# Moving the count-matrix sums, a code addition, a copy and a group of state products in a two-layer language-model kernel

**Trace summary.** The page is one execution under the profiler, slowest core; times in us unless marked ns, Lnnn a source line. Parts: engine busy times, 40 slices in busy tenths (PEclk is TensorE's granted clock), DMA queues, the critical chain, the costliest instruction groups (busy, mean ns, idle before and its releaser), DMA issues. The chain is left out here.

```text
span 702.2 us, 13972 instructions
## 1 busy us (share of the span) xinstructions
PE 498.6 (71%) x3870; PEld 406.8 (58%) x3871; DVE 392.8 (56%) x1491; ACT 354.3 (50%) x991; POOL 284.0 (40%) x461
## 2 busy tenths in 40 slices
PE   5678884656756866787878786325189999999940
PEld 1636674325643446566666675312079999999940
DVE  4235545678998789946665857544024434434315
ACT  3124441687687886346776554300046566556520
POOL 2522351444433334331321266757415445455440
PEclk9557887676895577999999988656689999999985
DMA  7400000000000000023000011113277777777319
GB/s 247 131 1 2 2 2 2 0 1 1 1 1 2 0 1 2 0 91 151 1 1 1 5 40 35 47 43 113 76 183 207 206 207 203 210 200 203 95 50 309
DMA packets 44144, 53.97 MB, mean 77 GB/s; under 512 B 9950, under 2 KB 28643, under 8 KB 43836
## 3 DMA queue, kind: packets, MB, share of 16 engines
q1 hardware_dynamic: 38332, 44.28, 22.1%
q0 software_dynamic: 4608, 8.54, 3.5%
q10 hardware_dynamic: 1152, 0.54, 0.3%
HBM read 41.56 MB, written 12.81 MB: 77 GB/s over the span
## 5 line engine op out<-in xcount | busy, mean ns | idle before, releaser
L1980 POOL DMA_INDIRECT ys_rows<-yo,dest x80 | 78.7, 984 | 99.8 <-POOLq L1977 65.3
L2061 ACT ACTIVATE hid<-acc,w1b 128x128 f32<-128x128 f32 x320 | 87.1, 383 | 56.6 <-ACTq L2058 56.6
L2113 PE MATMUL acc<-w_all,hid 128*128 x640 | 85.0, 281 | 2.5 <-PEq L2110 1.6
L2102 PE MATMUL acc<-xT,w1b 128*128 128x128 f32 x640 | 80.2, 280 | 1.8 <-PEq L2098 1.7
L2113 PEld LDWEIGHTS acc<-w_all,hid 128*128 128x128 f32 x640 | 77.5, 191 | 6.8 <-issue 4.6
L1314 ACT ACTIVATE signs<-act,neg_t 128x512 bf16<-128x512 f32 (+1 forms) x108 | 68.9, 640 | 21.1 <-POOL neg_t L1208 13.0
L2102 PEld LDWEIGHTS acc<-xT,w1b 128*128 128x128 f32 x640 | 76.3, 195 | 3.2 <-issue 3.1
L683 POOL DMA_INDIRECT xs_rows<-xr,posi x64 | 64.4, 1006 | 27.8 <-issue 17.9
L1935 DVE COPY xT<-acc 128x256 f32<-128x256 f32 x40 | 17.0, 425 | 82.2 <-DVEq L1934 82.2
L1597 PE MATMUL acc<-ident,kept 128*128 128x128 f32 x120 | 24.8, 381 | 31.2 <-DVEq L941 20.6
L1597 PEld LDWEIGHTS acc<-ident,kept 128*128 128x128 f32 x120 | 20.7, 200 | 34.2 <-DVEq L941 22.1
(11 more groups left out here) (321 smaller groups left out, 1217.7 us busy)
## 6 DMA issues: line engine op xcount, KB each, us to landing
w1b<-in_w1b SPq DMA_DIRECT2D x80, 258.0 KB
xg<-xs_rows SPq DMA_DIRECT2D x80, 66.0 KB
w_all<-in_w SPq DMA_DIRECT2D x1, 4096.0 KB, 13.3
w_all<-ys_rows SPq DMA_DIRECT2D x16, 256.0 KB, 5.6
code_r<-in_ids SPq DMA_DIRECT2D x1, 2048.0 KB, 8.3
out<-h SPq DMA_DIRECT2D x16, 128.0 KB, 3.7
ys_rows<-yo,dest POOLq DMA_INDIRECT x80
xs_rows<-xr,posi POOLq DMA_INDIRECT x64, 2.3
```

Source lines behind the costliest of these rows:

```text
L1980: nc.gpsimd.indirect_dma_start(ys_dram[:, :], bass.IndirectOffsetOnAxis(dest[:, m, n:n + 1], 0), yo[:, m, n, :], None, bounds_check=TOPK * ...
L2061: m = nc.scalar.activation(hid[:, at, c, :], acc[:, at, c * P:(c + 1) * P], ACT.Gelu, bias=w1b[:, n, FF + c:FF + c + 1])
L2102: t = nc.tensor.matmul(acc[:, at, c * P:(c + 1) * P], w1b[:, n, c * P:(c + 1) * P], xT[:, at, :], start=True, stop=True)
L2113: t = nc.tensor.matmul(acc[:, at, 0:P], hid[:, at, c, :], w2_all[:, bass.ds(row // REGION, 1), c, :].rearrange("p a c -> p (a c)"), start= ...
```

**Starting point.**

- median of three runs: 700.49 us
- profiled execution, its own time: 704.72 us
- its span in the trace: 702.2 us
- granted TensorE clock, mean: 0.823
- busy: PE / DVE / ACT / POOL: 71% / 56% / 50% / 40%
- first block ends, feed-forward part begins: about 116.7 us
- unit 0's last threshold written: 139.42 us
- ScalarE waits for the fourth group's transposed rows: 1.00 us, at 148.35 us
- last unit's product (PE, 2.94 us) begins: 305.55 us
- second group's states begin on PE: 310.49 us

**Task.**

```python
emb  = concat([emb_table[ids], stft(onehot(ids)) @ proj_w + proj_b])
h    = emb + attention(layernorm(emb))          # layer 0, 8 heads, pairs of rows swapped
a    = gelu(layernorm(h) @ in_patterns.T);  a = keep_top(a, 64)
p    = gelu(a @ process_w.T);  w = softmax(keep_top(p, 128)) @ process_values
o    = gelu(w @ output_w.T);   h = h + keep_top(o, 64) @ output_patterns
q, k, v, g = projections(layernorm(h))          # layer 1
for chunk i of 64 rows:                          # running sums of the gated q
    Q[i] = cumsum(g * q) + (last + retrieve(k[i], history) if i else 0)
out  = h + softmax(wedge(rope(norm(Q))) @ wedge(rope(norm(k))).T, sink) @ [v, v_null]
out  = out + mixture_of_experts(layernorm(out))  # 16 experts, 2 of them for each token
```

**Modification.**

- `hot_l` and the five `row_sums` are computed in the first block: the one-hot rows on VectorE while TensorE spreads the embeddings, the products in banks 1 to 6, which are free there, the copies of `sums` on ScalarE. `run_sum` is loaded with the codes and cast by ScalarE.
- The addition of the frame number to the 128x4096 codes, and the ten small `code_n` operations, go from GpSimd to VectorE.
- The copy of `gram` comes behind the marking of unit 2.
- In the last unit `states(1)` and `kind_spread(1)` stand between TensorE's transposes and its products, and ScalarE's `expand_spots(1)`, `expand_sums(1)` and `value_rows(1)` come earlier.

```diff
@@ -160,12 +160,17 @@
...
 
+        sums = sb("sums", [P, 4 * len(SPOTS), P], bf16)
+        s_sp, s_sc2 = sem("sums_psum"), sem("sums_ready")
+        s_hl, s_rh, s_cr = sem("hot_rows_ready"), sem("run_ready"), sem("codes_ready")
+
         early = ctx.enter_context(ExitStack())
...
         with ExitStack() as ph:
+            hot_l = sb("hot_l", [P, 4 * len(SPOTS), P], bf16, ph)
             ids_c = sb("ids_c", [P, B], i32, ph)
...
@@ -205,7 +210,7 @@
...
                 "attn_placed", "attn_added"))
-            GROUPS, STEPS0, REST = 4, PAIRS // 2, 29
+            GROUPS, STEPS0, REST = 4, PAIRS // 2, 28
             ended = [(s_zero, 7), (s_zv, 4), (s_hot, 1), (s_hotk, 1), (s_spec, 6), (s_sq, 6), (s_sum, 1), (s_mag, 1), (s_enc, 1), (s_encs, 1),
...
@@ -231,14 +236,14 @@
...
                                      (frame_r[:, :], a["frame_no"].partition_broadcast(P)), (spot_row[:, :], a["spot_row"]),
-                                     (row_no[:, :], a["row_no"].partition_broadcast(P))):
+                                     (row_no[:, :], a["row_no"].partition_broadcast(P)), (run_sum[:, :], a["run_sum"])):
                         sp.dma_start(dst, src).then_inc(s_load["codes"], 16)
...
                             (vnull_rows[:, :], a["v_null"].partition_broadcast(P)), (cos_t[:, :], a["cos"]),
-                            (sin_t[:, :], a["sin"]), (run_sum[:, :], a["run_sum"]), (causal[:, :], a["causal"]),
+                            (sin_t[:, :], a["sin"]), (causal[:, :], a["causal"]),
                             (r_w[:, :], a["r_w"]), (rb_rows[:, :], a["r_b"].partition_broadcast(P)),
...
@@ -265,10 +270,8 @@
...
 
-                    pool.wait_ge(s_load["codes"], 16 * 4)
-                    link(pool, s_pchain, g_.tensor_tensor(code_r[:, :, :], code_r[:, :, :],
-                                                          frame_r[:, :].unsqueeze(1).to_broadcast([P, B, P]), ALU.add))
                     norm_power(pool, 0, 3)
+                    pool.wait_ge(s_cr, 1)
                     for b in range(1, GROUPS):
...
@@ -277,15 +280,11 @@
...
                     pool.sem_inc(s_pchain, -len(SPOTS))
-                    pool.wait_ge(s_hotk, 1)
-                    for n, (j, t) in enumerate(SPOTS):
-                        g_.tensor_scalar(code_n[:, n, :], code_c[:, :].rearrange("p (g j) -> p g j", j=8)[:, :, j],
-                                         float(KINDS * j - P * t), 1.0, ALU.add, ALU.mult).then_inc(s_pchain, 1)
                     pool.wait_ge(s_load["weights"], 16 * REST)
-                    for half, full in ((run_h, run_sum), (causal_h, causal), (ident_h, ident), (tri_h, tri), (ones_h, ones)):
+                    for half, full in ((causal_h, causal), (ident_h, ident), (tri_h, tri), (ones_h, ones)):
                         g_.tensor_copy(half[:, :], full[:, :]).then_inc(s_pchain, 1)
-                    pool.wait_ge(s_pchain, len(SPOTS) + 5)
-                    pool.sem_inc(s_pchain, -(len(SPOTS) + 5))
+                    pool.wait_ge(s_pchain, 4)
+                    pool.sem_inc(s_pchain, -4)
 
...
@@ -334,6 +333,10 @@
...
                                         bank[6][:, 0:n * P], ALU.add).then_inc(s_hda, 1)
+
+                    def hot_rows(n):
+                        v.tensor_tensor(hot_l[:, 4 * n:4 * n + 8, :], code_n[:, n:n + 2, :].rearrange("p n g -> p (n g)").unsqueeze(2).to_broadcast([P, 8, P]),
+                                        row_no[:, :].unsqueeze(1).to_broadcast([P, 8, P]), ALU.is_equal).then_inc(s_hl, 1)
 
...
@@ -355,9 +358,18 @@
...
                     dve.sem_inc(s_chain, -GROUPS)
+                    for n, (j, t) in enumerate(SPOTS):
+                        v.tensor_scalar(code_n[:, n, :], code_c[:, :].rearrange("p (g j) -> p g j", j=8)[:, :, j],
+                                        float(KINDS * j - P * t), None, ALU.add).then_inc(s_chain, 1)
+                    dve.wait_ge(s_chain, len(SPOTS))
+                    dve.sem_inc(s_chain, -len(SPOTS))
+                    dve.wait_ge(s_load["codes"], 16 * 5)
+                    v.tensor_tensor(code_r[:, :, :], code_r[:, :, :], frame_r[:, :].unsqueeze(1).to_broadcast([P, B, P]), ALU.add).then_inc(s_cr, 1)
                     dve.wait_ge(s_load["frames"], 16 * 3)
...
                     v.tensor_tensor(enc[:, :], bank[7][0:NFRAME * B, 0:D_STFT], pb[:, :], ALU.add).then_inc(s_encs, 1)
+                    for n in range(0, len(SPOTS), 2):
+                        hot_rows(n)
                     dve.wait_ge(s_load["table"], 16)
...
@@ -421,18 +433,29 @@
...
 
+                    def sums_copy(n):
+                        act.wait_ge(s_sp, n // 2 + 1)
+                        nc.scalar.activation(sums[:, 4 * n:4 * n + 8, :].rearrange("p (a g) l -> p a g l", a=2),
+                                             acc[:, 1 + n % 6:3 + n % 6, :].rearrange("p a (g l) -> p a g l", g=4), ACT.Copy).then_inc(s_sc2, 1)
+
                     for f in range(2 * NFRAME):
...
                     nc.scalar.activation(mag[:, :, :, :], mag[:, :, :, :], ACT.Sqrt).then_inc(s_mag, 1)
+                    act.wait_ge(s_load["codes"], 16 * 5)
+                    nc.scalar.activation(run_h[:, :], run_sum[:, :], ACT.Copy).then_inc(s_rh, 1)
                     act.wait_ge(s_frp, 1)
...
                     act.wait_ge(s_tms, 1)
+                    for n in (0, 2, 4):
+                        sums_copy(n)
                     keep_x(0)
-                    for g in range(2):
-                        keep_q(0, g)
+                    sums_copy(6)
+                    keep_q(0, 0)
+                    sums_copy(8)
+                    keep_q(0, 1)
                     keep_v(0)
...
@@ -526,6 +549,15 @@
...
                         m.then_inc(s_pl, 1)
+
+                    def row_sums(n):
+                        pe.wait_ge(s_hl, n // 2 + 1)
+                        if n >= 6:
+                            pe.wait_ge(s_sc2, n // 2 - 2)
+                        for g in range(8):
+                            m = nc.tensor.matmul(bank[1 + n % 6 + g // 4][:, g % 4 * P:(g % 4 + 1) * P], hot_l[:, 4 * n + g, :], run_h[:, :],
+                                                 start=True, stop=True)
+                        m.then_inc(s_sp, 1)
 
...
@@ -551,10 +583,15 @@
...
                     pe.wait_ge(s_tms, 1)
+                    pe.wait_ge(s_rh, 1)
+                    for n in (0, 2, 4):
+                        row_sums(n)
                     flip_rows(0)
+                    row_sums(6)
                     pe.wait_ge(s_load["heads"], 16 * 4)
-                    for g in range(2):
-                        project_q(0, g)
+                    project_q(0, 0)
+                    row_sums(8)
+                    project_q(0, 1)
                     for g in range(2):
...
@@ -577,9 +614,6 @@
...
 
-        sums = sb("sums", [P, 4 * len(SPOTS), P], bf16)
-        s_sp, s_sc2 = sem("sums_psum"), sem("sums_ready")
-        s_hl = sem("hot_rows_ready")
         opening = sb("opening", [P, 2 * NT * C])
...
@@ -606,7 +640,6 @@
...
             ffn_out = sb("ffn_out", [P, 2, G, C], f32, ph)
-            hot_l = sb("hot_l", [P, 4 * len(SPOTS), P], bf16, ph)
             rows_n = opening[:, 0:NT * C].rearrange("p (t c) -> p t c", t=NT)
...
@@ -1105,21 +1138,15 @@
...
                     rows_of(3)
-                    for n in range(0, len(SPOTS), 2):
-                        v.tensor_tensor(hot_l[:, 4 * n:4 * n + 8, :], code_n[:, n:n + 2, :].rearrange("p n g -> p (n g)").unsqueeze(2).to_broadcast([P, 8, P]),
-                                        row_no[:, :].unsqueeze(1).to_broadcast([P, 8, P]), ALU.is_equal).then_inc(s_hl, 1)
                     L(v.tensor_tensor(wedgeT[:, :], a_t[:, :], a_m[:, :], ALU.subtract))
                     v.tensor_tensor(wedgeT[:, :], wedgeT[:, :], ident[:, :], ALU.add).then_inc(s_wd, 1)
-                    for n in range(0, len(SPOTS), 2):
-                        dve.wait_ge(s_sp, n // 2 + 1)
-                        v.tensor_copy(sums[:, 4 * n:4 * n + 8, :].rearrange("p (a g) l -> p a g l", a=2),
-                                      acc[:, 6:8, :].rearrange("p a (g l) -> p a g l", g=4)).then_inc(s_sc2, 1)
                     mark(0)
                     take(0)
-                    dve.wait_ge(s_gr, 1)
-                    v.tensor_copy(gram[:, :], bank[7][:, 0:P]).then_inc(s_gc, 1)
                     for u in range(UNITS - 1):
                         mark(u + 1)
+                        if u == 1:
+                            dve.wait_ge(s_gr, 1)
+                            v.tensor_copy(gram[:, :], bank[7][:, 0:P]).then_inc(s_gc, 1)
                         if u in (2, 4):
...
@@ -1502,19 +1529,20 @@
...
                     kind_tanh(0)
+                    expand_spots(1)
                     keptT_copy(10)
...
                     value_rows(0)
+                    expand_sums(1)
                     kind_rowsT(1)
...
                     kind_raw(5)
+                    value_rows(1)
```

(27 more changed lines are left out.)

**After the run.** Run time went down by 1.3%.

The changed kernel takes 691.38 us (median of five runs, 691.11 to 696.15) against 700.49 us (699.15 to 704.62) for the kernel before. The ratio is 0.9865, with a 95% interval of 0.9834 to 0.9895: 1.35% or 9.5 us less, give or take 2. One run among the experiments, 702.23 us of the changed kernel with its seam put back, was in a slow state (granted clock 0.818) and is left out of that kernel's median and ratio.

The account below looks back on a forecast made before the run. Three places, each bound by a chain between engines rather than one full engine: front +2.1, opening and twelve units -7, seam -1.6, sum -6.5 us, so 694.0 us, range 688.5 to 699.5.

Parts of the forecast that it names:

- the front: First block: VectorE takes over GpSimd's code addition and moved work adds a little; claimed cost 2.1 us.
- the opening and the twelve units: Feed-forward part: waits at its opening go and VectorE starts earlier; claimed gain 7 us over twelve units.
- the seam: Passage to layer 1: second states and rotated rows' transposes no longer wait as before; claimed gain about 1.6 us.
- a later bias: Front: VectorE adds the bias only after its code addition, so embeddings and all behind come 1.5 to 2 us later.
- the products that move there: Front: moved products, copies and one-hot rows fall mostly into idle time of their engines, adding about 0.5 us.
- The addition: Front: VectorE's code addition, estimated at about 4.6 us from 1.15 us per 1,024 one-hot elements; GpSimd took 8.84 us.
- The wait at the opening: Feed-forward opening: ScalarE's 4.23 us wait for GpSimd's three-element operation beside VectorE's one-hot rows nearly goes, 3.5 us.
- ScalarE's second wait: Feed-forward opening: ScalarE's 1 us wait for the fourth group's transposed rows goes too.
- VectorE's earlier start: Feed-forward units: VectorE starts unit 0 up to 13 us earlier; total gain 7 us, somewhat more than ScalarE's 4.5 to 5.5.

**Why the prediction came out right in time and wrong in its terms.**

Forecast were 694.0 us (688.5 to 699.5), faster by over 0.5% with a chance of 0.77; measured are 691.38 us, 9.5 us less by the ratio. The time and the direction were right, in part by luck. The terms were +2.1 us for the front, -7 for the opening and the twelve units, and -1.6 for the seam. In the two profiled executions they came to -0.9, -2.9 and -4.6 us: none was right in size, and the errors offset.

**The main cause is not one thing but three, of 3 to 4 us each.** (1) The products of the sums fill TensorE's idle time at the front, and the clock rises earlier there in four of five traces: 40 products of no use at the same place made the kernel before 3.9 us faster. (2) GpSimd no longer waits for VectorE's one-hot rows at the opening of the feed-forward part: its first operation takes 0.20 us instead of 3.70, and with one-hot rows made there again the changed kernel was 4.6 us slower. (3) The second states stand ahead of the last product: alone that made the kernel before 4.9 us faster, 3.25 of them seen at the seam in the trace.

**The front was forecast to cost 2.1 us; it gives.** The forecast put 1.5 to 2 us on a later bias, behind VectorE's code addition, and 0.5 us on the products that move there. The delay was 0.73 us in the changed kernel's trace and 1.3 on the mean of five traces with the new front against three with the old, so that this part was a little high at most. The addition took 4.42 us where 4.6 had been estimated; since it ran as another kind of operation than the one it was priced from, this is partly luck. The 0.5 us for the moved products was wrong in sign: that is the step that failed at the front, for it left the clock out. With 40 products of no use placed there in the kernel before, and nothing moved, it became 3.9 us faster (ratio 0.9944, 0.9919 to 0.9969): the granted clock between 40 and 45 us went from 0.50 (1.2 GHz) to 1.00 (2.4 GHz), after TensorE had been busy for 11.2 of the 14 us before, instead of 8.2 (part of them at the full clock already), and a projection of two passes took 0.91 us instead of 1.65. With the sums' products put back at the opening, the first block ended where it had ended before the change.

Four of the five traces with filled idle time had the clock up between 35 and 42 us. The fifth is the profiled execution of the changed kernel: TensorE was busy for 12.2 of the same 14 us, and for 7.81 of the 8 us from 26 on, yet the clock stood at 0.50 up to 55 us. That run was the slowest of its five, and the others had a higher mean clock; that they had the earlier rise was not seen.

The Trainium skill, in "TensorE: Matmul & The Clock Gate", section "What's actually happening", says that the array runs at 1.2 GHz when it has been idle and at 2.4 GHz after it has been busy, and that the moment of the change varies from run to run. On the two levels the traces agree: 0.50 and 1.00 between 40 and 45 us. The trace of the changed kernel, half clock for over 20 us after a stretch in which TensorE was busy nearly throughout, does not bear out that being busy is enough; and the spread of the rise in kernels with the same products at the front, 35 to about 55 us, is far larger than the half microsecond that the page names. Why it came so late there is open.

**The wait at the opening: right.** Forecast was that a GpSimd operation on three elements, which took 3.70 us beside VectorE's one-hot rows, would take 0.2 us again, and that ScalarE would start 3.5 us earlier. It took 0.20 us, and ScalarE's wait fell from 4.23 to 0.69 us. From the first block's end to GpSimd's reading of the first count it takes 15.1 to 15.2 us instead of 18.7 in three traces with the wait gone, and 16.3 in the changed kernel's own, in which the granted clock there was 0.64 instead of about 0.75. With the five one-hot operations made again at the same place, in time in which VectorE idles, the GpSimd operation took 3.66 us, ScalarE waited 4.19 us, and the kernel was 4.6 us slower than the changed one (ratio 0.993, 0.9903 to 0.9958, against 0.9865).

The Trainium skill, in "SBUF — State Buffer", section "Who interferes with whom", says that a VectorE instruction with two SBUF inputs contends with a GpSimd instruction that reads SBUF, and calls the port pair that they share an exclusive lock. The trace of the kernel before agrees: the operation of 0.20 us, begun at 128.01, lasted until 131.71, when VectorE's one-hot rows had ended (131.45). It was held over three of VectorE's five instructions of 1.15 us, not over one.

**Seven microseconds over the twelve units: too much.** To the 3.5 us the forecast added 1 us for ScalarE's second wait and a share of VectorE's earlier start; ScalarE's counts were to come 4.5 to 5.5 us earlier. They came 3.4 and then 2.8 us earlier: the second wait went, but ScalarE waited 1.56 us for GpSimd's next threshold instead. VectorE did start 13.1 us earlier, and was 12 us ahead at the first flag, but 4.6 at the second and 3.8 at the last, of which 0.9 come from the first block: about 2.9 us for the whole part in this trace (3.1 with the seam put back, 6.8 in the trace with ScalarE's copies earlier, whose time was no better).

VectorE stood still for 6.98 us at the second unit's flag, behind TensorE, which waited for ScalarE. With ScalarE's copies put two counts earlier that wait fell, and one of 6.41 us for ScalarE's activations came instead, with no gain in time (ratio 0.9857, 0.9828 to 0.9886). An engine that gets ahead of its supplier waits at the next exchange. The forecast had named ScalarE as the limit and still paid VectorE some 2 us above ScalarE's shift; that is the step that failed. That the lead was worth nothing shows also with the products and copies of the sums back at the opening: VectorE then began 9.5 us later than in the changed kernel and read the fifth unit's flag at the same time (207.21 and 207.31 us).

**The seam, 1.6 us: right in the step it named, half of the whole.** The seam alone gave 1.6 us up to the first rotated rows and 1.66 more at the third group's states, which ran at the full clock instead of 0.65 to 0.75; in the changed kernel's own trace the first of these is 2.9 us, with the clock at full in the last unit too. Timed, the seam alone gave 4.9 us (ratio 0.993, 0.9905 to 0.9955). The forecast had priced the order of the work and left out the clock behind it. Which activity holds the clock up there was not tried.

**The sum, and what stays open.** 3.9 (clock at the front, timed) + 3.5 (GpSimd's wait, trace) + 3.25 (seam, trace) - 0.7 (bias, trace) = 9.95 us, against 9.5 measured. The agreement is better than its parts: by their times the three experiments give 3.9, 4.6 and 4.9, together 13.4 us. The two profiled executions differ by 8.9 us with the clock at half at the front in both (0.9 at the front, 2.9 in the opening and the units, 4.6 at the seam, 0.5 behind it), so that pair has its gain without the first cause; how much the other runs owe to it was not seen. The part behind the seam, which no edit touches, takes 363.4 to 367.7 us in the eight traces, a scatter as large as any of the terms.

With the seam undone in the changed kernel the time did not rise (ratio 0.9849, 0.9809 to 0.9888), although its trace shows the slow third states; so beside the other parts the seam is worth at most about 2 us by the times and 3 to 5 by the traces, and this was not resolved. The third cause is shown in the kernel before only.

With products and copies of the sums back at the opening the kernel lost 7.4 us (ratio 0.9971, 0.9942 to 0.9999); the missing clock at the front accounts for 3.9, if it is worth the same there. The other 3.5 are not VectorE's lost lead by the trace, which is level with the changed kernel's at the fifth unit's flag; it loses 3.7 us from there to the last, at a granted clock of 0.65 instead of 0.71. Why the clock is lower there stays open.

**What to carry to other kernels.**

Before moving work, look at the granted clock of the stretch it leaves and of the one it enters: filling TensorE's gaps just before a dense stage at half clock can be worth more than the work's own time (here 3.9 us), though not in every execution. When a three-element operation takes microseconds, look at what VectorE does beside it; such work costs even where VectorE is idle. A lead of one engine counts only as far as its slowest supplier, so price it by the supplier's shift.

**What the runs showed of the hardware that had not been expected.**

- Forty bfloat16 products whose results nothing reads, in 14 us that had 5.8 us of TensorE idle time, made a 704 us kernel 3.9 us faster (ratio 0.9944).
- The rise of the clock is not certain. With TensorE busy for 7.81 of the 8 us from 26 to 34 it stayed at 0.50 up to 55 us in one trace; with 7.48 of the same 8 us it was at full from 35 us on in another, whose front has the same work.
- The first block's end moved between 108.8 and 115.8 us over eight traces, with the clock, the two forms of the front and the landing of the data, more than most terms of the forecast.
- From the fifth unit's flag to the last, where the kernels do nearly the same, the eight traces take between 85.9 us (granted clock 0.76) and 91.7 us (0.65).
